# Attention and MoE block on eight cores: weight stream and first pieces reordered, router weights moved to GpSimd

**Trace summary.** How to read it: one execution, slowest core, us unless ns; L and a number is a source line. 1 busy time by engine, 2 the same in 40 slices (tenths; PEclk the granted TensorE clock), 3 DMA queues, 4 the chain that set the end, 5 groups by cost and what they waited for, 6 DMA issues and landing times.

```text
span 158.3 us, 2597 instructions; the slowest of 8 cores (157.5 to 158.3 us)
## 1 busy us (share of the span) xinstructions
PE 148.9 (94%) x882; PEld 129.0 (82%) x882; DVE 135.8 (86%) x319; ACT 114.9 (73%) x213; POOL 3.6 (2%) x12
## 2 busy tenths in 40 slices
PE   6879999999999999999999999999999999999970
PEld 6679999898888688888888888887877888888870
DVE  1866744899898999989899898998899999999864
ACT  3165865989798989888897986963765898777600
POOL 1300000000000000000000000011000000000001
PEclk9999999999999999999999999999999999999999
DMA  6999999999999999997786748473699499970001
GB/s 142 149 380 276 331 327 325 337 329 333 344 331 323 333 335 298 232 261 224 228 224 132 248 132 215 132 203 116 159 235 324 150 259 290 315 234 32 0 0 66
DMA packets 6636, 36.83 MB, mean 233 GB/s; under 512 B 864, under 2 KB 1248, under 8 KB 3040
## 3 DMA queue, kind: packets, MB, share of 16 engines
q1 hardware_dynamic: 6480, 36.54, 76.4%
q10 hardware_dynamic: 144, 0.13, 0.2%
HBM read 36.41 MB, written 0.26 MB: 232 GB/s over the span
## 4 chain that ended last, share of the span: by engine, by line
PE 78%; DMA 9%; DVE 6%; ACT 2%; SPq 1%; issue 1%; DVEq 0%; ACTq 0%
DMA raw<-w_q 9%; PE psS L322 6%; PE psS L326 6%; PE psS L323 6%; PE psQ L323 5%; PE psQ L326 5%; PE psQ L322 5%; PE psS L446 4%; PE psW L322 4%; PE psW L323 4%; PE psW L326 3%; DVE cut_lo L609 3%; PE psS L445 3%; PE psX L359 2%; PE psQ L359 2%; PE psX L384 2%
## 5 line engine op out<-in xcount | busy, mean ns | idle before, releaser
L609 DVE TENSOR_TENSOR cut_lo<-raw,cut_hi 128x1024 fp32r<-128x1024 f32 (+1 forms) x66 | 76.2, 1186 | 6.8 <-ACT cut_hi L856 6.6
L856 ACT ACTIVATE cut_hi<-raw 128x1024 fp32r<-128x1024 f32 (+1 forms) x66 | 64.8, 1031 | 1.6 <-DMA raw<-w_lat 1.5
L922 ACT ACTIVATE probs<-probs,nmax 128x128 f32<-128x128 f32 (+1 forms) x32 | 14.2, 445 | 3.4 <-DVE nmax L675 3.3
L322 PE MATMUL psS<-cut_hi,xT_hi 128*128 128x512 f32 x40 | 16.1, 402 | 0.1
L323 PE MATMUL psS<-cut_lo,xT_hi 128*128 128x512 f32 x40 | 15.8, 394 | 0.0
L326 PE MATMUL psS<-cut_hi,xT_lo 128*128 128x512 f32 x40 | 15.5, 396 | 0.0
L322 PE MATMUL psW<-cut_hi,o_hi 128*128 128x512 f32 x32 | 13.2, 411 | 0.4 <-issue 0.4
L323 PE MATMUL psW<-cut_lo,o_hi 128*128 128x512 f32 x32 | 12.6, 394 | 0.0
L338 PE MATMUL psX<-ident 128*128 128x128 f32 x66 | 9.6, 311 | 1.6 <-POOL ident L300 1.6
L856 ACT ACTIVATE hid_hi<-psT 128x256 fp32r<-128x256 f32 x10 | 3.8, 384 | 9.7 <-PE psT L569 9.7
L338 PEld LDWEIGHTS psX<-ident 128*128 128x128 f32 x66 | 9.3, 226 | 1.7 <-POOL ident L300 1.6
(11 more groups left out here) (184 smaller groups left out, 328.8 us busy)
## 6 DMA issues: line engine op xcount, KB each, us to landing
raw<-w_gu SPq DMA_DIRECT2D x10, 1024.0 KB, 6.7
raw<-w_q SPq DMA_DIRECT2D x8, 1024.0 KB, 16.7
raw<-w_o SPq DMA_DIRECT2D x8, 1024.0 KB, 12.1
raw<-w_dn SPq DMA_DIRECT2D x10, 512.0 KB, 4.7
raw<-w_lat SPq DMA_DIRECT2D x2, 512.0 KB, 8.8
raw<-w_k SPq DMA_DIRECT2D x1, 1024.0 KB, 11.5
raw<-w_v SPq DMA_DIRECT2D x1, 1024.0 KB, 19.2
x_own<-x SPq DMA_DIRECT2D x1, 256.0 KB, 3.3
```

Source lines behind the costliest of these rows:

```text
L322: nc.tensor.matmul(dst, hi_l, hi_r, start=start and n == 0, stop=False)
L609: nc.vector.tensor_tensor(cut_piece(cut_lo, c, q), raw_piece(c, q), fp(cut_piece(cut_hi, c, q)), ALU.subtract).then_inc(cut_done, 1)
L856: return nc.scalar.activation(dst, src, ACT.Copy)
L922: nc.scalar.activation(p, p, ACT.Exp, bias=nmax[:, i:i + 1], accum_out=rsum[:, i:i + 1]).then_inc(exp_done, 1)
```

**Old kernel.**

| | before |
|---|---|
| time, median of 3 | 159.71 us |
| the profiled execution's own time | 160.15 us |
| its span, slowest core | 158.3 us |
| TensorE (PE) busy | 148.9 us, 94% |
| PE weight load busy | 129.0 us, 82% |
| VectorE (DVE) busy | 135.8 us, 86% |
| ScalarE (ACT) busy | 114.9 us, 73% |
| GpSimd (POOL) busy | 3.6 us, 2% |
| DVE in 40-50 / 60-70 / 80-90 us of the span | 9.28 / 9.47 / 9.47 us of 10 |
| granted PE clock, mean | 1.000 |

**Task.**

```python
x = x + layernorm(attention(layernorm(x)))     # x: 4 x 256 x 512, fp32
x = x + layernorm(moe(layernorm(x)))

# attention: 32 heads of 128, 8 key/value groups, causal
q = h @ Wq.T                                   # Wq: 4096 x 512
k_cmp, v_cmp = split(concat(h @ Wk_down.T, h @ Wv_down.T per group))   # 2 x 256 latents
k, v = k_cmp @ Wk_up.T, v_cmp @ Wv_up.T        # 1024 x 256 each
out = softmax(mask(q k.T / sqrt(128))) @ v @ Wo.T

# moe: a shared MLP of 512, and 16 experts of 128 of which each token takes 2
shared = (silu(g_s) * u_s) @ shared_w_down.T
probs = softmax(h @ gate_w.T)                  # 16 columns
topk_vals, topk_idx = top_k(probs, 2)          # then divided by their sum
combine = sum of one_hot(topk_idx) * topk_vals
moe = sum over e of combine[:, e] * ((silu(g_e) * u_e) @ w_down[e].T)
out = moe + shared
```

**Patch.** The second and third chunks of the stream change places, so that the first queries' weights come ahead of the keys'. Three chunks are cut in pieces of other shapes: the first piece is a quarter chunk's first half. ScalarE's and VectorE's lists of cuts are rearranged, with ScalarE up to one piece further ahead in the iterations. In iteration 1 the values come before the queries, and the turn of the probabilities of iteration 2 goes to the end of iteration 1. The list of the expert stage has one chunk more cut after most iterations.

The normed sum `x1` is made, transposed and split in three parts of 1, 1 and 2 blocks of 128 columns, and all high passes of the first expert block come before the logits and all low ones after them. The router's sum is taken by the exponential itself; its top values come from `max` and `max_index`, and the weights of the experts are computed on GpSimd, in nine instructions that each wait for the one before.

```diff
-    stream = [("lat", 0), ("k", 0), ("q", 0), ("q", 1), ("v", 0)]
+    stream = [("lat", 0), ("q", 0), ("k", 0), ("q", 1), ("v", 0)]
...
-PIECES = [(c, q) for c in CUT for q in range(0, quarters(c), piece_quarters(c))]
-PIECE_AT = {(c, q + j): n for n, (c, q) in enumerate(PIECES) for j in range(piece_quarters(c))}
+def chunk_pieces(c):
+    whole, first, second = slice(0, QUARTER), slice(0, QUARTER // 2), slice(QUARTER // 2, QUARTER)
+    return {"lat": [((0,), first), ((1,), first), ((2, 3), first), ((0, 1), second), ((2, 3), second)],
+            "k": [((0, 2), first), ((0, 2), second), ((1, 3), whole)],
+            "v": [((0, 2), whole), ((1, 3), whole)]}.get(STREAM[c][0], [((q, q + 1), whole) for q in range(0, quarters(c), 2)])
+PIECES = [(c, *piece) for c in CUT for piece in chunk_pieces(c)]
+PIECE_AT = {(c, q, block): n for n, (c, qs, cols) in enumerate(PIECES) for q in qs
+            for block in range(cols.start // P, cols.stop // P)}
...
-FFN_TO_CUT = [("gu", 3)] + [("dn", u) for u in range(1, PAIRS - 2)] + [("dn", PAIRS - 1)] * 2
+FFN_TO_CUT = [("dn", 1)] + [("gu", u + 3) for u in range(1, PAIRS - 3)] + [("dn", PAIRS - 2)] + [("dn", PAIRS - 1)] * 2
...
-        bank_x1 = [psX[:, 0:2 * P], psQ[:, 0:2 * P]]
+        bank_x1 = [psX[:, 0:P], psO[:, 0:P], psQ[:, 0:2 * P]]
...
+        X1_PARTS = [slice(0, 1), slice(1, 2), slice(2, 4)]
...
+            pool.wait_ge(top_done, 2)
+            then(nc.gpsimd.tensor_copy(chosen_at[:], top_at[:, 0:2]))
+            then(nc.gpsimd.tensor_scalar(first[:], number[:], chosen_at[:, 0:1], None, ALU.is_equal))
+            then(nc.gpsimd.tensor_scalar(second[:], number[:], chosen_at[:, 1:2], None, ALU.is_equal))
+            then(nc.gpsimd.tensor_tensor(first[:], first[:], second[:], ALU.add))
+            then(nc.gpsimd.tensor_tensor(first[:], first[:], gate_p[:], ALU.mult))
+            then(nc.gpsimd.tensor_tensor(tinv[:], highest[:, 0:1], highest[:, 1:2], ALU.add))
+            then(nc.gpsimd.tensor_tensor(tinv[:], tinv[:], neg_one[:], ALU.pow))
+            then(nc.gpsimd.tensor_tensor(tinv[:], tinv[:], rstd[:, R:R + 1], ALU.mult))
+            nc.gpsimd.tensor_scalar(comb[:], first[:], tinv[:], None, ALU.mult).then_inc(comb_done, 1)
+            deviation(Y)
...
-                turn_probs(i)
+                if i != 2:
+                    turn_probs(i)
                 if i < 2:
                     late_keys(2 * i + 4)
                 for g in before:
@@ -519,12 +554,18 @@
                 if i + 1 < NG:
                     scores(i + 1)
                 attend(i)
+                if i == 1:
+                    values(3)
                 if i + 2 < NG:
                     queries(i + 2)
-                if i < 2:
-                    values(i + 2)
+                if i == 0:
+                    values(2)
                 for g in behind:
                     project(g, (2, 3) if g in before else range(HPG))
+                if i == 1:
+                    turn_probs(2)
                 if i + 2 < NG:
                     turn_queries(i + 2)
...
+            def first_gate_up_high():
+                for part, cs in enumerate(X1_PARTS):
+                    pe.wait_ge(xT_hi_done, 4 + part)
+                    for c in range(cs.start, cs.stop):
+                        hi, lo = weights(AT["gu", 0], slice(c * QUARTER, (c + 1) * QUARTER))
+                        nc.tensor.matmul(bank_gu[0], xT_hi[:, c, 0:OWN], hi, start=c == 0, stop=False)
+                        nc.tensor.matmul(bank_gu[0], xT_hi[:, c, 0:OWN], lo, start=False, stop=False)
+            def first_gate_up_low():
+                for part, cs in enumerate(X1_PARTS):
+                    pe.wait_ge(xT_lo_done, 4 + part)
+                    for c in range(cs.start, cs.stop):
+                        hi, _ = weights(AT["gu", 0], slice(c * QUARTER, (c + 1) * QUARTER))
+                        mm = nc.tensor.matmul(bank_gu[0], xT_lo[:, c, 0:OWN], hi, start=False, stop=c == CH - 1)
+                mm.then_inc(gu_mm, 1)
...
             turn_x1()
-            gate_up(0, (0, 1))
+            first_gate_up_high()
             logits()
-            gate_up(0, (2, 3))
+            first_gate_up_low()
...
-            cut(4)
-            latents_out(0, 1)
-            latents_out(1, 1)
+            cut(5)
+            for j in range(4):
+                latents_out(j, 1)
+            lat_low(0)
             cut(2)
-            latents_out(2, 1)
-            lat_low(0)
-            lat_low(1)
             nc.vector.tensor_scalar(x_in[0][:], x_in[0][:], mean_var[:, X0, 0:1], None,
                                     ALU.subtract).then_inc(x_centred, 1)
+            lat_low(1)
             dve.wait_ge(mask_landed, 16)
             row_max(0)
             cut(2)
             normalise_probs(0)
-            cut(2)
+            cut(1)
             v_low(0)
+            cut(1)
             v_low(1)
+            cut(1)
             for i in range(NG):
-                todo = pieces_to(TO_CUT[i]) - n_cut[0] - (i >= NG - 2)
+                todo = pieces_to(TO_CUT[i]) - n_cut[0] - (i in (0, NG - 2, NG - 1))
                 pT_low(i)
+                if i == 1:
+                    cut(1)
                 if i + 1 < NG:
                     row_max(i + 1)
-                cut(min(2, todo))
+                cut(2)
                 if i + 1 < NG:
                     normalise_probs(i + 1)
+                if i == 1:
+                    v_low(3)
                 o_low(i)
-                if i < 2:
-                    v_low(i + 2)
-                cut(todo - min(2, todo))
+                if i == 0:
+                    cut(1)
+                    v_low(2)
+                    continue
+                cut(todo - (3 if i == 1 else 2))
...
-            for half in range(2):
-                at = slice(half * HID // 2, (half + 1) * HID // 2)
+            for cs in X1_PARTS:
+                at = slice(cs.start * P, cs.stop * P)
                 nc.vector.scalar_tensor_tensor(out=x1[:, at], in0=y_mid[:, at], scalar=rstd[:, A:A + 1],
                                                in1=x_in[0][:, at], op0=ALU.mult, op1=ALU.add).then_inc(x1_added, 1)
-            dve.wait_ge(x1_added, 2)
...
             cut(1)
-            def route():
+            def shift_logits():
                 dve.wait_ge(router_mm, 1)
                 then(nc.vector.tensor_reduce(tmax[:], bank_logits, AX_X, ALU.max))
                 then(nc.vector.tensor_scalar(gate_p[:], bank_logits, tmax[:], None, ALU.subtract))
+            def find_top():
                 dve.wait_ge(router_exp, 1)
-                then(nc.vector.tensor_reduce(tsum[:], gate_p[:], AX_X, ALU.add))
                 then(nc.vector.reciprocal(tinv[:], tsum[:]))
                 then(nc.vector.tensor_scalar(gate_p[:], gate_p[:], tinv[:], None, ALU.mult))
...

...
-                then(nc.vector.tensor_scalar(chosen[:], rank[:], low_rank[:], None, ALU.is_equal))
-            def combine():
-                then(nc.vector.tensor_tensor(tsum[:], top1[:], top2[:], ALU.add))
-                then(nc.vector.reciprocal(tinv[:], tsum[:]))
-                then(nc.vector.tensor_tensor(tinv[:], tinv[:], rstd[:, R:R + 1], ALU.mult))
-                then(nc.vector.tensor_tensor(first[:], first[:], second[:], ALU.add))
-                then(nc.vector.scalar_tensor_tensor(out=comb[:], in0=first[:], scalar=tinv[:], in1=gate_p[:],
-                                                    op0=ALU.mult, op1=ALU.mult))
+                nc.vector.max(highest[:], gate_p[:]).then_inc(top_done, 1)
+                dve.wait_ge(top_done, 1)
+                nc.vector.max_index(top_at[:], highest[:], gate_p[:]).then_inc(top_done, 1)
...
+                dve.wait_ge(comb_done, 1)
...
-            route()
+            shift_logits()
             cut(1)
+            find_top()
...
-                if u == 0:
-                    choose(top1, first, gate_p)
                 hidden_low(u)
-                if u == N_SHARED_PAIRS - 1:
-                    then(nc.vector.scalar_tensor_tensor(out=left[:], in0=first[:], scalar=-2.0, in1=gate_p[:],
-                                                        op0=ALU.mult, op1=ALU.add))
-                    choose(top2, second, left)
-                    combine()
+                if u == 1:
                     nc.vector.tensor_scalar(x1[:], x1[:], mean_var[:, X0, 0:1], None, ALU.add).then_inc(x1_shifted, 1)
-                    todo = ahead
                 cut(todo - ahead)
...
             def lat_high(part):
-                act.wait_ge(lat_act_done, 10)
-                high(lat_dve_done, 6, lat_hi[part][:], lat[:, part, :, :], lat_hi_done)
+                act.wait_ge(lat_act_done, 8)
+                high(lat_dve_done, 8, lat_hi[part][:], lat[:, part, :, :], lat_hi_done)
...
+            cut(3)
+            for j in range(4):
+                latents_out(j, 0)
+            lat_high(0)
             cut(2)
-            latents_out(0, 0)
-            latents_out(1, 0)
```

(126 more changed lines are left out.)

22 lines of the change are left out of this document (8 added, 14 removed).

**After the run.** Run time went down by 0.52%.

The changed kernel takes 159.04 us (median of 9 runs, 158.85 to 159.47) against 159.78 us before (median of 9). The ratio is 0.9948, with a 95% interval of 0.9933 to 0.9963: 0.7 to 0.8 us faster, where 2.8 us were forecast.

What follows compares the result with a forecast made beforehand. TensorE was taken to bound the kernel nearly everywhere, with VectorE a close second. The terms 0.75 + 0.8 + 0.3 + 0.5 + 0.4 sum to 2.75 us off 159.7, giving 156.9 us, range 155.0 to 158.8.

Steps and rivals of the forecast that it cites:

- The sign: Whole kernel: the change makes it faster, chance 0.88; within 0.2% 0.05, slower 0.07.
- saving 0.9 us: Behind the attention: 0.5 us counted for the middle layer norm and 0.4 us for the router.
- The start: First cuts and first queries: narrower pieces, earlier query weights and a kept lead save 0.5 to 1.0 us, counted as 0.75.
- Narrower first pieces: At the start: first pieces half as wide shorten TensorE's 1.01 us wait for the first cut_lo by about 0.5 us.
- Waits in iterations 1 and 2: TensorE's 0.56 us for q_turned and 0.37 us at the projection, both put behind ScalarE's cuts; reordering saves 0.8 us.
- 0.3 us at the end of the attention: VectorE follows, no longer waiting for ScalarE's cuts and with slack from its earlier start: 0.3 us saved.
- The middle layer norm: Normed sum x1 and first expert passes: narrower first part and high passes not waiting for low ones, 0.5 us together.
- The narrower first part: Middle: first part of x1 half as wide as one of two that took 0.88 us together, saving 0.2 us.
- The high passes ahead of the low ones: First expert block: high passes no longer wait for low ones, saving 0.3 us.
- The router: About 2.5 us of small instructions leave VectorE; as TensorE had work most of that time, 0.4 us saved.
- GpSimd's chain: Nine instructions for the experts' weights at 0.55 us each: 5 us from about 113 us, weights there by 119 us.
- my worst case: TensorE behind later cuts early on, GpSimd's chain doubled and holding the first routed pair: 160.7 us; slower given 0.07.

Runs made afterwards that it cites:

- the attention's part alone: Kernel before plus the change's stream order, first pieces and attention orders; normed sum in halves, router and experts' list as before: 158.46 us against 159.67, ratio 0.9920.
- the part behind it alone: Kernel before plus everything of the change from the attention's output on, new experts' list included; stream, pieces, attention orders as before: 160.79 us against 160.18, ratio 1.0026.

**Why the prediction was wrong.**

The time fell from 159.78 to 159.04 us; 156.9 us were forecast, with 155.0 as the lower and 158.8 as the upper bound, and the result lies above it. The sign was right, the sum was not.

**The main cause.** The whole gain was made in the attention, and the part behind it costs time instead of saving 0.9 us. The kernel with the attention's part alone took 158.46 us against 159.67 (ratio 0.9920), with the part behind it alone 160.79 against 160.18 us (1.0026, interval 1.0011 to 1.0041). What costs most is the new list of cuts for the experts: it puts a third cut of 1.2 us on VectorE between the products `hid` of the first and the second expert pair, just where the router's small instructions had left room. TensorE's segment between the first two transposes of hidden tiles rises from 3.15 to 3.81 us, and with the old list put back alone it is 3.03 us and the kernel takes 158.52 us. Two kernels that ran on one chip and differed in this list alone, both with ScalarE two pieces ahead in the last iteration, took 159.07 us (new list) and 158.40 us (old).

The cut alone would not have made all of the 0.66 us. VectorE needs only 0.20 us more from one product's end to the next (3.95 and 4.15 us). The other 0.46 us is a lead that it had lost: the first product was ready 0.85 us before its transpose and is now ready 0.39 us before it, as TensorE comes 0.2 us earlier from the layer norm, and the router's exponential, behind which ScalarE makes the `silu` of this product, comes 0.2 us later.

Term by term, as medians of the 8 cores in the traces:

- *The start, 0.75 us forecast: right in size.* The latents' first pass starts at 10.50 us instead of 11.41, 0.9 us earlier, and the lead is kept. Narrower first pieces were to give 0.5 us of it and give 0.47: from ScalarE's first cut to that pass it takes 1.03 us instead of 1.50. The other 0.44 us is an earlier landing of the first weights, which nothing in the prediction had counted; whether it belongs to the change stays open (the first cut starts at 9.09 to 9.66 us in the six kernels with the new start, at 9.74 and 9.91 us in the two with the old one).
- *Waits in iterations 1 and 2, 0.8 us forecast: the size right, one cause misread.* From the latents' first pass to the scores of group 3 it takes 41.17 us instead of 42.14. The waits of 0.56 and 0.37 us are gone. The second was not behind ScalarE's cuts, as I had it: in the kernel's text the first projection waits for VectorE's low part of the last values, which ended 0.11 us before the projection's pass. Now the values come before the queries and it ends 0.77 us before that pass, without a wait; no run has this edit alone.
- *0.3 us at the end of the attention, as VectorE gets slack: wrong sign.* ScalarE a piece ahead makes three pieces in the last iteration before it takes out the attention output, and the last projection ends 0.61 us later. VectorE, which had been 0.44 us behind that projection, is 0.20 behind now: a loss of 0.37 us at the statistics. With two pieces there the projection's end comes back by 0.57 us, but VectorE's cuts keep 0.2 of it, and the time didn't show the rest (159.07 us). I had taken "ScalarE ahead" as a gain everywhere and not asked what stands behind its third piece.
- *The middle layer norm, 0.5 us forecast: two terms mis-sized.* The narrower first part was put at 0.2 us and gives 0.18. The high passes ahead of the low ones were put at 0.3 us and give 0.03: the passes are the same, and they had hardly a wait to avoid, as before the change TensorE's first low pass started 0.23 us after the high pass ahead of it (108.43 and 108.66 us), the usual distance. What I had not counted: all high passes now stand ahead of the logits, so the router starts 0.24 us later after the statistics (6.12 to 6.36 us). With the router and the list as before these two edits cost 0.2 us to the end (49.52 against 49.30 us).
- *The router, 0.4 us forecast: the step that failed.* It counted what left VectorE and not what the new list put in its place; the list was not in the sum at all. With the old list the move of the router is worth 0.7 us (48.80 against 49.52 us from the attention's statistics to the end), more than forecast. With the new list the stretch takes 49.60 us, and all of it is gone.
- *GpSimd's chain, estimated at 5 us: too short, and harmless.* It took 8.04 us (111.53 to 119.57 us), 1.6 times the estimate; my worst case had twice the estimate and a first routed pair held up by it. But the third transpose, which needs the first product made with these weights, followed the expert passes without a wait.

The traces' terms (the start, the first iterations, the later ones, the last projection and its statistics, the layer norm with the first expert pair, the stretch between the first two transposes, the rest) add to 0.91 + 0.97 - 0.05 - 0.37 + 0.21 - 0.66 + 0.10 = 1.1 us, 1.6 less than the 2.75 forecast: the experts and the router are 1.0 us of the shortfall, the end of the attention 0.7, the middle layer norm 0.3, and the start and the first iterations take 0.3 back. The times show 0.74 us: the profiled execution of before was 0.37 us above that kernel's median. The earlier landing of the first weights, 0.44 us, is of this size, but that the two are the same isn't shown.

**What to carry to other kernels.**

When a change takes work off an engine, look at once at what its list puts in that place: here four small instructions (0.9 us together) left VectorE between two products for which TensorE waits, and one cut of 1.2 us more took more than their room. An engine sent one piece ahead comes later to whatever stands next in its order (here the last projection ended 0.61 us later, with cuts of 1 us on ScalarE); ask it of every iteration, the last above all, where the pieces are no longer needed soon. And where a change has parts in two stages, price each from its own segment: a shift gained early was passed on through 43 us of a stretch bound by TensorE (42.73 us before, 42.78 after), and the 0.78 us that the old list gives back between two transposes were 0.80 us at the last statistics.

**What the runs showed of the hardware.**

GpSimd's small instructions stand still while VectorE subtracts one SBUF tensor from another. On 128x16 they take 0.22 to 0.34 us with no cut beside them, and much more when one of VectorE's cuts (`cut_lo<-raw,cut_hi`, both inputs in SBUF) runs: `second<-number,chosen_at` took 2.23 us behind two cuts in a row (112.02 to 114.37 us) and 1.17 us in the kernel with the old list, where only one ran (112.43 to 113.65 us); `comb<-first,tinv` took 1.31 us beside a cut and 0.34 us in that kernel without one. Each of these, and the power of 128x1 (1.53 us beside a cut, 0.55 us alone), started after a cut had started and ended 0.1 to 0.4 us after a cut had ended. The cuts themselves took 1.22 us as ever. The Trainium skill's page "SBUF — State Buffer", section "Who interferes with whom", says that a VectorE instruction with two SBUF inputs contends with a GpSimd instruction that reads SBUF. It says too that the port pair which the two share is an exclusive lock. These rows agree. What I hadn't expected is that GpSimd didn't get its turn between two cuts that follow each other, in the 2.23 us above; two more kernels with the new list have 2.22 and 2.23 us in that place.

The two new instructions for the top values are cheap: `max` 0.18 us and `max_index` 0.09 + 0.17 us on 128x16, in the timeline of the changed kernel.
